# Summing a unit's two states on VectorE before TensorE adds them to the output

## The chip, the cores and the metric

The kernel runs on one NeuronCore of a Trainium2 chip. Its time is the device time of one execution in microseconds (us); lower is better. The engines named below are TensorE (PE in the profile, PEld for its weight loads), VectorE (DVE), ScalarE (ACT), GpSimd (POOL) and SyncE (SP), which here only issues transfers. All data of the part that is changed is float32.

## What is computed

A tower of three state-space blocks (k = 0, 1, 2) and one feed-forward block with attention, for 2048 tokens of width 192. The change is inside the recurrence of the three state-space blocks. For each of 384 channels d, each state n and each token t:

```
deltaA = exp(delta[..., None] * A)
dBu    = delta[..., None] * Bm[:, :, None, :] * u[..., None]
h[t]   = deltaA[t] * h[t-1] + dBu[t]
y      = einsum('bldn,bln->bld', h, Cm)     # sum over the states n of h * C
y      = y + u * D
```

Blocks 0 and 1 have 16 states, block 2 has 64.

## The kernel before

Channels lie on partitions: 384 channels are three tiles of 128 (j = 0, 1, 2). Tokens are cut into four chunks c of 512. States are taken in pairs. One **unit** is one pair of states of one channel tile in one chunk, so its data is two tiles of 128 partitions by 512 tokens. Three units in a row (j = 0, 1, 2 of the same pair) are called a **group** here. There are 4·8 = 32 groups in block 0, 32 in block 1 and 4·32 = 128 in block 2: 192 groups, 576 units.

Every engine has its own instruction stream, written out by hand, and waits on semaphores. For one unit v:

- TensorE, `drive(v)` (line 1090): four matmuls of 256 columns put delta·u·B for both states into PSUM. The trace records each 32-bit matmul as two instructions, so a unit has 8 rows of it. It waits until the scans of unit v-2 are done.
- ScalarE, `decay` (line 563): two exponentials of 128x512 give deltaA for both states. ScalarE also spreads B (line 582).
- VectorE (line 810): one scan of 128x512 for each of the two states. One input is in SBUF (`a_slot`), one in PSUM, and the result h goes to SBUF, to one of six slots of `h_slot` (`H_RING` = 6). It waits for `drive`, `decay`, and for the sum of unit v-6, which frees the slot.
- ScalarE, `carry` (line 570): after the third unit of a group it copies the last token's states aside; GpSimd waits for it.
- GpSimd (line 433): one multiplication of 128x1024, h times C in place, both inputs in SBUF. It does the three units of a group one after the other, then waits for the next `carry`. It sets semaphore `s_hc`.
- TensorE, `add_up(v)` (line 1106): for each of the two states one matmul of 512 columns with the identity as weights adds the product to the PSUM bank that holds y (four rows of the trace). It waits for `s_hc` and sets `s_ysum`. At the head of a chunk line 1103 first puts u·D there.

TensorE's order is `add_up(v - 5)`, `drive(v)`, `add_up(v - 4)`, `drive(v + 1)`, and so on (`SUM_LAG` = 5). At the end of each chunk VectorE's `take_y` (line 798) multiplies the summed y with the gate. Outside the recurrence there are projections, a convolution, the softplus of delta (lines 769 to 790, where VectorE and GpSimd's line 426 work together), a small scaling on VectorE (line 779, beside GpSimd's line 423), and at the end routing, attention and the feed-forward part (from about 2640 us of the span on).

Of the kernel before, what the change touches and what calls it, by code (L numbers as in the profile page):

```python
# [16 lines left out]
ALU = mybir.AluOpType  # L17
# [17 lines left out]
PAIR = 2  # L35
# [1 line left out]
Q0 = (0, BLOCK_Q[0], BLOCK_Q[0] + BLOCK_Q[1], sum(BLOCK_Q))  # L37
SB = CK // P
A_RING, H_RING, C_RING, D_RING = 4, 6, 4, 3
A_AHEAD, D_AHEAD, SUM_LAG = 3, 2, 5  # L40
NB = 3
KT_BLOCKS = L // P
A_LOG_MAX = 85.0
# [24 lines left out]
def build(nc, x, emb, norm_w, w_in, conv_w, conv_b, x_proj, dt_w, dt_b, a_log, d_skip, w_out, ffn, consts, out):  # L68


    with ExitStack() as ctx:
# [3 lines left out]
        def sem(name):  # L75
            return ctx.enter_context(nc.semaphore(name))
# [21 lines left out]
        ident = sb("ident", [P, P])  # L98
# [38 lines left out]
        h_slot = scratch[:, 0:NJ * L].rearrange("p (s n t) -> p s n t", s=H_RING, n=PAIR)  # L137
# [103 lines left out]
        s_scan = sem("s_scan")  # L241
        s_carry = sem("s_carry")
        s_hc = sem("s_hc")
        s_ysum = sem("s_ysum")
        s_y = sem("s_y")
        s_outproj = sem("s_outproj")
# [58 lines left out]
        def bn(b, rows=P):  # L305
            return bank[0:rows, b, :]
# [100 lines left out]
        def unit(k, v):  # L407
            q = v // NJ
            return Q0[k] * NJ + v, Q0[k] + q, q // (BLOCK_N[k] // PAIR), q % (BLOCK_N[k] // PAIR), v % NJ

        UNITS = [NJ * q for q in BLOCK_Q]
# [268 lines left out]
        def _(dve):  # L680
# [54 lines left out]
            for k in range(NB):  # L735
                n, R = BLOCK_N[k], BLOCK_R[k]
                norm_dve(k, 1e-5, norm_sb[:, k] if k < 2 else None)
                G = min(P, 2 * n)

                def convolve(c):  # L740

                    for j in range(NJ):
                        dve.wait_ge(s_xr, NJ * (NC * k + c) + j + 1)
                    for t in range(TAPS):
                        for j in range(NJ):
                            src, w = xr[:, j, c * CK + t:c * CK + t + CK], conv_w_sb[:, k, j, t:t + 1]
                            if t == 0:
                                ins = dve.tensor_scalar(u[:, j, ck(c)], src, w, None, ALU.mult)
                            else:

                                dve.wait_ge(s_tap, NJ * ((TAPS - 1) * (NC * k + c) + t - 1) + j + 1)
                                ins = dve.scalar_tensor_tensor(u[:, j, ck(c)], src, w, u[:, j, ck(c)], ALU.mult, ALU.add)  # L752
                            ins.then_inc(s_conv if t == TAPS - 1 else s_tap, 1)

                def stage_rows(c):

                    dve.wait_ge(s_bc_rows, NC * k + c + 1)
                    dve.tensor_copy(row_stage[0:G, c, :], bn(4 + c % 2, G)).then_inc(s_staged, 1)
                    dve.wait_ge(s_bt_in, NC * k + c + 1)
                    dve.tensor_copy(b_turned[:, SB * c:SB * c + SB, 0:n],  # L760
                                    bank[:, 3, 0:SB * n].rearrange("p (b n) -> p b n", b=SB)).then_inc(s_bt, 1)

                def log1p(c):

                    if c < 2:
                        dve.wait_ge(s_relu_exp, 2 * k + c + 1)
                    dve.wait_ge(s_ln, NC * k + c + 1)
                    v, w = soft[:, :, ck(c)], dtu[:, :, ck(c)]
                    link(dve.tensor_scalar(v, v, 1.0, 1.0, ALU.add, ALU.subtract))
                    link(dve.tensor_tensor(w, w, v, ALU.subtract))  # L770
                    dve.tensor_tensor(delta[:, :, ck(c)], delta[:, :, ck(c)], w, ALU.add).then_inc(s_delta, 1)  # L771

                for c in range(NC):
                    convolve(c)
                    if c >= 2:
                        stage_rows(c - 2)
                dve.wait_ge(s_spread, NC * (k + 1))
                for j in range(NJ):
                    dve.tensor_scalar(diag[:, j, :], ident[:], vec_sb[:, 1, k, j:j + 1], None, ALU.mult).then_inc(s_diag, 1)
                dve.memset(state[:], 0.0)  # L780
                stage_rows(2)
                stage_rows(3)
                log1p(0)
                log1p(1)
                dve.wait_ge(s_a_mat, k + 1)
                dve.tensor_scalar(a_sb[k][:], a_sb[k][:], -1.0, None, ALU.mult).then_inc(s_a_ready, 1)
                for c in (2, 3):

                    dve.wait_ge(s_exp, NC * k + c + 1)
                    ins = dve.tensor_tensor(delta[:, :, ck(c)], delta[:, :, ck(c)], soft[:, :, ck(c)], ALU.add)  # L790
                link(ins)
                log1p(2)
                log1p(3)

                def take_y(c):

                    dve.wait_ge(s_ysum, NJ * (Q0[k] + (c + 1) * (n // PAIR)))
                    dve.tensor_tensor(gate[:, :, ck(c)], bank[:, 0:3, :], gate[:, :, ck(c)], ALU.mult).then_inc(s_y, 1)

                for v in range(UNITS[k]):  # L800
                    at, _, c, pair, j = unit(k, v)
                    b0 = BU_BANKS[at % 2]
                    bu = bank[:, b0:b0 + 2, :].rearrange("p b (t n) -> p n (b t)", n=PAIR)
                    dve.wait_ge(s_bu, at + 1)
                    if at >= H_RING:
                        dve.wait_ge(s_ysum, at - H_RING + 1)
                    for i in range(PAIR):
                        state_n = PAIR * pair + i
                        dve.wait_ge(s_a, PAIR * at + i + 1)
                        dve.tensor_tensor_scan(h_slot[:, at % H_RING, i, :], a_slot[:, at % A_RING, i, :], bu[:, i, :],  # L810
                                               state[:, j, state_n:state_n + 1], ALU.mult, ALU.add).then_inc(s_scan, 1)
                    if c and (pair, j) == (1, 1):
                        take_y(c - 1)
                take_y(NC - 1)
                for c in range(NC):
                    dve.wait_ge(s_outproj, NC * k + c + 1)
                    first, second = OUT_BANKS[c]
                    dve.tensor_tensor(resid[:, :, ck(c)], resid[:, :, ck(c)], bank[0:CH, first:second + 1:second - first, :],
                                      ALU.add).then_inc(s_resid, 1)
# [18 lines left out]
            for i in range(2):  # L838
                ins = dve.tensor_scalar(yw[0:CH, i, :], yw[0:CH, i, :], ffn_vec[:, 0, i:i + 1], ffn_vec[:, 1, i:i + 1],
                                        ALU.mult, ALU.add)  # L840
# [97 lines left out]
        def _(pe):  # L938
# [9 lines left out]
            for c in range(NC):  # L948
                for i in range(2):
                    for t in range(CK // P):  # L950
# [3 lines left out]
                        ins = pe.transpose(bank[0:CH, 2 * c + i, t * P:(t + 1) * P], tok_rows[:, b, i * CH:(i + 1) * CH], ident[:])  # L954
# [39 lines left out]
            for k in range(NB):  # L994
# [32 lines left out]
                for c in range(NC):  # L1027
# [6 lines left out]
                    for j in range(NJ):  # L1034
                        ins = pe.matmul(bn(4 + c % 2, M), w_x_sb[k][:, j, 0:M], u[:, j, ck(c)], start=j == 0, stop=j == NJ - 1)  # L1035
                    ins.then_inc(s_bc_rows, 1)
                    if k == 2:
                        if c:
                            pe.wait_ge(s_bt, NC * k + c)
                        for j in range(NJ):  # L1040
                            ins = pe.matmul(bn(3, 1), w_x_sb[k][:, j, G:G + 1], u[:, j, ck(c)], start=j == 0, stop=j == NJ - 1)
# [14 lines left out]
                    for b in range(SB):  # L1056
                        for j in range(NJ):
                            ins = pe.matmul(bank[:, 3, b * n:(b + 1) * n], u[:, j, c * CK + b * P:c * CK + (b + 1) * P], w_x_sb[k][:, j, 0:n],  # L1058
                                            start=j == 0, stop=j == NJ - 1)
# [35 lines left out]
                def add_up(v):  # L1095

                    at, _, c, pair, j = unit(k, v)
                    last = pair == n // PAIR - 1
                    if (pair, j) == (0, 0):
                        if k + c:  # L1100
                            pe.wait_ge(s_y, NC * k + c)
                        for m in range(NJ):
                            pe.matmul(bn(m), diag[:, m, :], u[:, m, ck(c)], start=True, stop=False, skip_group_check=True)  # L1103
                    pe.wait_ge(s_hc, at + 1)
                    for i in range(PAIR):
                        ins = pe.matmul(bn(j), ident[:], h_slot[:, at % H_RING, i, :], start=False, stop=last and i == PAIR - 1,  # L1106
                                        skip_group_check=True)
                    ins.then_inc(s_ysum, 1)

                for c in range(2):  # L1110
                    for j in range(NJ):
# [1 line left out]
                for v in range(UNITS[k]):  # L1113
                    _, _, c, pair, j = unit(k, v)
# [41 lines left out]
            for b in range(KT):  # L1156
                ins = pe.transpose(bank[:, 4 + b // 4, (b % 4) * P:(b % 4 + 1) * P],
                                   prob_wide[:, b].rearrange("p e m -> p (e m)"), ident[:])
# [25 lines left out]
            for c in range(NC):  # L1184
                for i in range(2):
                    ins = pe.matmul(bn(2 * c + i, CH + i), width_mask_b[:, i * CH:(i + 1) * CH + i], chosen[:, ck(c)],
                                    start=True, stop=True)
# [214 lines left out]
```

## Time and profile before

| what | us |
|---|---|
| median of three runs | 3608.29 (3606.6 to 3612.28) |
| profiled execution | 3615.78 |
| its span, first to last instruction | 3614.0 |
| TensorE busy in it | 3323.2 |
| VectorE busy in it | 2316.1 |
| GpSimd busy in it | 1482.3 |
| mean granted TensorE clock, as a share of full | 0.936 |

The span is one profiled execution. "Busy" is the time in which an engine has at least one instruction running. In a timeline row the first number is the start in us from the start of the span, the second the duration; where rows are merged (x3), the duration is from the start of the first to the end of the last. An instruction's record can begin some hundredths of a microsecond before the one ahead of it on the same engine ends.

### The profile page before, as it was taken

How to read it: one execution, taken by the hardware profiler on the slowest of the kernel's cores; microseconds unless marked ns; L12 is line 12 of the kernel's file. 1: busy time of each engine (PE TensorE's matmuls, PEld its weight loads, DVE VectorE, ACT ScalarE, POOL GpSimd, SP SyncE). 2: the span in 40 equal slices, each digit the busy share in tenths (PEclk: the TensorE clock that was granted, in tenths of full speed). 3: DMA queues.
4: the chain of work that ended last, by engine and by line, in shares of the span. 5: the costliest groups of instructions: out<-in, count | busy, mean ns of one | idle time of the engine just before them, and what ended most of it. 6: DMA issues, size and time to landing. Idle time of an engine off the chain costs nothing.

```text
span 3614.0 us, 35355 instructions
## 1 busy us (share of the span) xinstructions
PE 3323.2 (92%) x11946; PEld 1827.1 (51%) x11946; DVE 2316.1 (64%) x2465; ACT 1903.1 (53%) x3696; POOL 1482.3 (41%) x649
## 2 busy tenths in 40 slices
PE   5799998799998799999999999999975799899998
PEld 2466663466653466666666666666633222222223
DVE  4566665576655477767776777677655688788821
ACT  2475543565533566656665666566413156555640
POOL 1255660265550266666665666566613000000000
PEclk9699999799998799999999999999986599999999
DMA  3112110122110112212221212121111300100000
GB/s 41 25 41 47 44 39 1 24 47 47 47 30 3 27 47 52 48 47 53 50 50 47 53 48 52 47 53 48 34 33 45 113 9 6 26 9 5 0 1 18
DMA packets 73331, 131.78 MB, mean 36 GB/s; under 512 B 10908, under 2 KB 18079, under 8 KB 73184
## 3 DMA queue, kind: packets, MB, share of 16 engines
q1 hardware_dynamic: 70720, 122.02, 14.3%
q0 software_dynamic: 2464, 7.87, 1.2%
q8 instruction: 85, 1.39, 0.2%
q14 instruction: 62, 0.51, 0.0%
HBM read 117.92 MB, written 11.80 MB: 36 GB/s over the span
## 4 chain that ended last, share of the span: by engine, by line
PE 83%; DVE 8%; issue 3%; ACT 2%; DMA 2%; SPq 1%; POOL 0%; ACTq 0%; DVEq 0%; POOLq 0%
PE bank L1106 27%; PE bank L1090 27%; PE bank L1222 5%; PE bank L1251 4%; PE bank L1235 4%; PE bank L1125 2%; PE bank L1058 2%; PE bank L1341 2%; PE bank L1004 2%; PE bank L1103 1%; PE bank L1292 1%; DVE region L752 1%; DVE region L770 1%; DVE scratch L810 1%; PE bank L1035 1%
## 5 line engine op out<-in xcount | busy, mean ns | idle before, releaser
L810 DVE TENSOR_TENSOR_SCAN scratch<-stack,state,bank 128x512 f32<-128x512 f32 x1152 | 1410.4, 1267 | 670.3 <-PE bank L1090 640.3
L1090 PE MATMUL bank<-region,scratch 128*128 128x256 f32 x4608 | 1099.9, 381 | 47.7 <-ACT region L582 42.8
L1090 PEld LDWEIGHTS bank<-region,scratch 128*128 128x128 f32 x4608 | 877.6, 191 | 416.9 <-issue 308.8
L1106 PE MATMUL bank<-scratch,ident 128*128 128x512 f32 x2304 | 1080.9, 592 | 0.0
L563 ACT ACTIVATE stack<-region,a 128x512 f32<-128x512 f32 x1152 | 765.9, 713 | 433.4 <-DVE scratch L810 433.3
L433 POOL TENSOR_TENSOR scratch<-scratch,c_row 128x1024 f32<-128x1024 f32 x288 | 671.2, 2360 | 439.4 <-ACT state L570 439.4
L433 POOL TENSOR_TENSOR scratch<-scratch,weights 128x1024 f32<-128x1024 f32 x288 | 671.3, 2361 | 324.9 <-ACT state L570 324.9
L1106 PEld LDWEIGHTS bank<-scratch,ident 128*128 128x128 f32 x2304 | 435.1, 189 | 321.1 <-issue 289.4
L883 DVE TENSOR_REDUCE b_turned<-bank 128x1 f32<-128x512 f32 x768 | 478.9, 683 | 134.6 <-PE bank L1222 133.8
L582 ACT ACTIVATE region<-ident,b_turned 128x128 f32<-128x128 f32 x1536 | 508.7, 399 | 0.0
L662 ACT ACTIVATE scratch<-bank 128x1024 f32<-128x1024 f32 x384 | 373.3, 1021 | 236.3 <-PE bank L1251 235.9
L1222 PE MATMUL bank<-region,stack 96*128 96x512 bf16 x512 | 194.6, 429 | 38.1 <-DMA stack<-qk_parts 33.4
L570 ACT ACTIVATE state<-scratch 128x6 f32<-128x6 f32 x192 | 40.6, 212 | 344.9 <-DVE scratch L810 344.9
L1235 PE MATMUL bank<-scratch,region 128*32 128x512 f32 x1536 | 207.3, 616 | 0.4 <-ACT scratch L662 0.4
L314 POOL DMA_DIRECT2D stack<-qk_parts x8 | 5.5, 682 | 421.0 <-ACT scratch L662 421.0
L1251 PE MATMUL bank<-stack,region 99*128 (+1 forms) x512 | 158.9, 398 | 13.6 <-DMA stack<-c_row 11.6
L1004 PE MATMUL bank<-region,weights 96*128 96x512 f32 x288 | 142.5, 658 | 0.0
L1222 PEld LDWEIGHTS bank<-region,stack 96*128 (+1 forms) x512 | 43.7, 102 | 191.3 <-DVE b_turned L883 113.3
L423 POOL TENSOR_TENSOR region<-region,scratch 128x1536 f32<-128x1536 f32 x6 | 20.4, 3424 | 270.7 <-ACT scratch L511 270.7
L426 POOL TENSOR_TENSOR region<-region 128x1536 f32<-128x1536 f32 x12 | 48.2, 4013 | 151.2 <-DVE region L771 151.2
L1004 PEld LDWEIGHTS bank<-region,weights 96*128 96x128 f32 x288 | 60.7, 213 | 76.8 <-issue 76.8
L1222 PE MATMUL bank<-scratch,stack 96*128 96x512 bf16 x256 | 90.7, 402 | 6.3 <-DMA stack<-qk_parts 3.6
(194 smaller groups left out, 1893.1 us busy)
## 6 DMA issues: line engine op xcount, KB each, us to landing
c_row<-c_rows SPq DMA_DIRECT2D x96, 512.0 KB, 4.9
weights<-c_rows SPq DMA_DIRECT2D x96, 512.0 KB, 5.0
qk_parts<-scratch SPq DMA_DIRECT2D x12, 384.0 KB
qk_parts<-region SPq DMA_DIRECT2D x12, 384.0 KB
stack<-qk_parts POOLq DMA_DIRECT2D x8, 384.0 KB, 3.8
region<-qk_parts SPq DMA_DIRECT2D x1, 1536.0 KB, 9.4
stack<-qk_parts SPq DMA_DIRECT2D x4, 384.0 KB, 12.0
scratch<-qk_parts POOLq DMA_DIRECT2D x1, 1536.0 KB, 9.7
```

Source lines behind the costliest of these rows:

```text
L433: pool.tensor_tensor(h, h, c_slot[pair_at % C_RING], ALU.mult).then_inc(s_hc, 1)
L563: act.activation(a_slot[:, at % A_RING, i, :], delta[:, j, ck(c)], ACT.Exp, scale=a_sb[k][:, j, state_n:state_n + 1]).then_inc(s_a, 1)
L582: ins = act.activation(b_diag[pair_at % D_RING][:, b, :, i], ident[:], ACT.Copy, scale=b_turned[:, SB * c + b, state_n:state_n + 1])
L662: act.activation(p_slot[:, 2 * (kt % 2) + half], bank[:, 2 * half:2 * half + 2, :], ACT.Exp).then_inc(f_p, 1)
L810: dve.tensor_tensor_scan(h_slot[:, at % H_RING, i, :], a_slot[:, at % A_RING, i, :], bu[:, i, :], state[:, j, state_n:state_n + 1], ALU.mu ...
L883: dve.tensor_reduce(max_part[:, m // 4, m % 4:m % 4 + 1], bank[:, 5 + m % MAX_RING, :], AX_X, ALU.max).then_inc(f_mred, 1)
L1004: ins = pe.matmul(bn(b), w_in_sb[:, i, m * P:(m + 1) * P], xn[:, i, ck(c)], start=i == 0, stop=i == 1)
L1090: ins = pe.matmul(bank[:, BU_BANKS[at % 2] + b // 2, b % 2 * (P * PAIR):(b % 2 + 1) * (P * PAIR)], dtu_turned[:, c % 2, b, j * P:(j + 1) * P],
L1106: ins = pe.matmul(bn(j), ident[:], h_slot[:, at % H_RING, i, :], start=False, stop=last and i == PAIR - 1, skip_group_check=True)
L1222: pe.matmul(bank[:, 5 + m % MAX_RING, :], q_stack[0:KR, q_cols(c, head, P, qt * P)], k_stack[g % 2][0:KR, head, r * CK:(r + 1) * CK], star ...
L1235: ins = pe.matmul(bank[32 * h:32 * h + 32, 4, :], v_sb[:, kt, HG * g + h, :], p_slot[:, 2 * (kt % 2) + h // 2, h % 2, :], start=kt == 0, s ...
L1251: ins = pe.matmul(bank[:, h, :], k_stack[g % 2][0:KR + 3, h, kt * P:(kt + 1) * P], q_stack[0:KR + 3, q_cols(c, h, CK)], start=True, stop=True)
```

## The change

VectorE gets one more instruction per unit, `fold_pair`: it adds the second state's product to the first state's, in place in the slot, once GpSimd's multiplication of that unit is done. Both inputs and the output are in SBUF. In VectorE's stream the fold of unit v-4 stands behind the two scans of unit v; the last four folds of a block stand at its end. TensorE's `add_up` waits for the fold instead of the multiplication and issues one matmul in place of two. Its place moves by one unit (`SUM_LAG` 5 to 6), and `take_y` moves by one unit with it.

```diff
-A_AHEAD, D_AHEAD, SUM_LAG = 3, 2, 5
+A_AHEAD, D_AHEAD, FOLD_LAG, SUM_LAG = 3, 2, 4, 6
...
+                def fold_pair(v):
+
+                    at = unit(k, v)[0]
+                    dve.wait_ge(s_hc, at + 1)
+                    dve.tensor_tensor(h_slot[:, at % H_RING, 0, :], h_slot[:, at % H_RING, 0, :], h_slot[:, at % H_RING, 1, :],
+                                      ALU.add).then_inc(s_folded, 1)
+
...
-                    if c and (pair, j) == (1, 1):
+                    if v >= FOLD_LAG:
+                        fold_pair(v - FOLD_LAG)
+                    if c and (pair, j) == (1, 2):
                         take_y(c - 1)
+                for v in range(UNITS[k] - FOLD_LAG, UNITS[k]):
+                    fold_pair(v)
...
-                    pe.wait_ge(s_hc, at + 1)
-                    for i in range(PAIR):
-                        ins = pe.matmul(bn(j), ident[:], h_slot[:, at % H_RING, i, :], start=False, stop=last and i == PAIR - 1,
-                                        skip_group_check=True)
-                    ins.then_inc(s_ysum, 1)
+                    pe.wait_ge(s_folded, at + 1)
+                    pe.matmul(bn(j), ident[:], h_slot[:, at % H_RING, 0, :], start=False, stop=last,
+                              skip_group_check=True).then_inc(s_ysum, 1)
```

VectorE's stream in the steady part of a block, before. The rows are scans of the units; the names in brackets are the semaphores waited for (`s_bu` is `drive`, `s_a` is `decay`, `s_ysum` the sum that frees the slot):

```order
L810 SCALAR_TENSOR_TENSOR scratch<-stack,state,bank 128x512 [waits s_a,s_ysum,s_bu]
L810 SCALAR_TENSOR_TENSOR scratch<-stack,state,bank 128x512 [waits s_a]
L810 SCALAR_TENSOR_TENSOR scratch<-stack,state,bank 128x512 [waits s_a,s_ysum,s_bu]
L810 SCALAR_TENSOR_TENSOR scratch<-stack,state,bank 128x512 [waits s_a]
L810 SCALAR_TENSOR_TENSOR scratch<-stack,state,bank 128x512 [waits s_a,s_ysum,s_bu]
```

VectorE's stream at the same place now (the scans have become line 818, the fold is line 805):

```order
L805 TENSOR_TENSOR scratch<-scratch 128x512 [waits s_hc]
L818 SCALAR_TENSOR_TENSOR scratch<-stack,state,bank 128x512 [waits s_a,s_ysum,s_bu]
L818 SCALAR_TENSOR_TENSOR scratch<-stack,state,bank 128x512 [waits s_a]
L805 TENSOR_TENSOR scratch<-scratch 128x512 [waits s_hc]
L818 SCALAR_TENSOR_TENSOR scratch<-stack,state,bank 128x512 [waits s_a,s_ysum,s_bu]
```

A fold, with a wait for GpSimd's multiplication of four units earlier, now stands between every two pairs of scans.

TensorE's stream in the steady part of a block, before:

```order
L1106 MATMUL bank<-scratch,ident 128x512 [waits s_hc]
L1106 MATMUL bank<-scratch,ident 128x512
L1090 MATMUL bank<-region,scratch 128x256 [waits s_b_diag,s_scan]
L1090 MATMUL bank<-region,scratch 128x256 x3
L1106 MATMUL bank<-scratch,ident 128x512 [waits s_hc]
```

TensorE's stream now (`drive` has become line 1102, `add_up` line 1117):

```order
L1117 MATMUL bank<-scratch,ident 128x512 [waits s_folded]
L1102 MATMUL bank<-region,scratch 128x256 [waits s_b_diag,s_scan]
L1102 MATMUL bank<-region,scratch 128x256 x3
L1117 MATMUL bank<-scratch,ident 128x512 [waits s_folded]
L1102 MATMUL bank<-region,scratch 128x256 [waits s_b_diag,s_scan]
```

One of the two matmuls per unit is gone, and the wait in front of it is for VectorE's fold, no longer for GpSimd.

## Rows read from the trace of the kernel before

**Rows 1.** The page: busy time of each engine, then its costliest groups of instructions.

```profile
PE 3323.2 (92%) x11946; PEld 1827.1 (51%) x11946; DVE 2316.1 (64%) x2465; ACT 1903.1 (53%) x3696; POOL 1482.3 (41%) x649
...
L810 DVE TENSOR_TENSOR_SCAN scratch<-stack,state,bank 128x512 f32<-128x512 f32 x1152 | 1410.4, 1267 | 670.3 <-PE bank L1090 640.3
```

**Rows 2.** Stretch of block 2 without a chunk's end: busy (instructions), clock, DMA.

```profile
core 0: us, PE busy (x) PEld busy (x) DVE busy (x) ACT busy (x) POOL busy (x), PEclk, DMA share, GB/s
1300.00:1600.00 300.00, 300.00 (x1046) 197.59 (x1045) 213.19 (x174) 188.14 (x435) 202.84 (x87) 1.00 0.22 51
```

**Rows 3.** Timeline of one group: PE, DVE, ACT, POOL (start, duration, idle before).

```profile
258.31 1.88 PE L1106 MATMUL bank<-scratch,ident 128*128 128x512 f32 x4
260.02 1.90 PE L1090 MATMUL bank<-region,scratch 128*128 128x256 f32 x8
261.76 1.88 PE L1106 MATMUL bank<-scratch,ident 128*128 128x512 f32 x4
...
261.96 2.45 DVE L810 TENSOR_TENSOR_SCAN scratch<-stack,state,bank 128x512 f32<-128x512 f32 x2 [1.00 <-PE bank L1090]
265.41 2.45 DVE L810 TENSOR_TENSOR_SCAN scratch<-stack,state,bank 128x512 f32<-128x512 f32 x2 [1.00 <-PE bank L1090]
...
267.89 0.21 ACT L570 ACTIVATE state<-scratch 128x6 f32<-128x6 f32 x1 [1.52 <-DVE scratch L810]
...
257.83 6.99 POOL L433 TENSOR_TENSOR scratch<-scratch,weights 128x1024 f32<-128x1024 f32 x3 [3.35 <-ACT state L570]
268.18 2.36 POOL L433 TENSOR_TENSOR scratch<-scratch,weights 128x1024 f32<-128x1024 f32 x1 [3.36 <-ACT state L570]
```

**Rows 4.** VectorE: ten scans in a row; an addition with two SBUF inputs (min/median/max ns).

```profile
187.99 11.82 DVE L810 TENSOR_TENSOR_SCAN scratch<-stack,state,bank 128x512 f32<-128x512 f32 x10 [9.99 <-ACT stack L563]
...
L931 DVE TENSOR_TENSOR resid<-resid,scratch x8: 686/686/689, 3541.0 to 3608.3; 96x512 f32<-96x512 f32 x8
```

**Rows 5.** Softplus of block 0: VectorE and GpSimd instructions, both with two SBUF inputs.

```profile
L770 DVE TENSOR_TENSOR region<-region,scratch x12: 1759/3046/4353, 148.3 to 1245.3; 128x1536 f32<-128x1536 f32 x12
L426 POOL TENSOR_TENSOR region<-region x12: 3428/3812/5049, 152.0 to 1251.5; 128x1536 f32<-128x1536 f32 x12
...
148.32 1.76 DVE L770 TENSOR_TENSOR region<-region,scratch 128x1536 f32<-128x1536 f32 x1
151.95 3.82 POOL L426 TENSOR_TENSOR region<-region 128x1536 f32<-128x1536 f32 x1 [36.51 <-DVE region L771]
153.04 4.35 DVE L770 TENSOR_TENSOR region<-region,scratch 128x1536 f32<-128x1536 f32 x1
159.19 1.75 DVE L790 TENSOR_TENSOR region<-region,scratch 128x1536 f32<-128x1536 f32 x1
159.26 4.97 POOL L426 TENSOR_TENSOR region<-region 128x1536 f32<-128x1536 f32 x1 [3.49 <-DVE region L771]
159.19 6.66 DVE L790 TENSOR_TENSOR region<-region,scratch 128x1536 f32<-128x1536 f32 x2
```

**Rows 6.** Block 0, before the recurrence: two GpSimd instructions in a row beside VectorE.

```profile
108.63 3.42 POOL L423 TENSOR_TENSOR region<-region,scratch 128x1536 f32<-128x1536 f32 x1 [84.65 <-ACT scratch L511]
112.02 3.42 POOL L423 TENSOR_TENSOR region<-region,scratch 128x1536 f32<-128x1536 f32 x1
109.86 2.27 DVE L779 TENSOR_SCALAR diag<-ident,vec_sb 128x128 f32<-128x128 f32 x1
112.06 3.47 DVE L779 TENSOR_SCALAR diag<-ident,vec_sb 128x128 f32<-128x128 f32 x1
```

**Rows 7.** End of a chunk in block 0: VectorE's last instruction, TensorE's first after it.

```profile
285.46 1.73 DVE L798 TENSOR_TENSOR region<-bank,region 128x1536 f32<-128x1536 f32 x1
...
287.25 4.41 PE L1103 MATMUL bank<-region,diag 128*128 128x512 f32 x6 [3.76 <-DVE region L798]
```

**Rows 8.** Attention: TensorE's gaps (in brackets), then the stretches after six such gaps.

```profile
2869.78 1.03 PE L1251 MATMUL bank<-stack,region 99*128 x2 [2.05 <-DMA stack<-c_row]
2921.14 0.60 PE L1251 MATMUL bank<-stack,region 99*128 x2 [1.99 <-DMA stack<-c_row]
3023.80 0.61 PE L1251 MATMUL bank<-stack,region 99*128 99x512 bf16 x2 [1.56 <-DMA stack<-c_row]
...
2869.70:2877.00 7.30, 7.21 (x26) 2.44 (x27) 4.36 (x7) 3.98 (x4) 0.00 (x0) 0.68 0.01 2
2921.10:2926.00 4.90, 4.86 (x18) 1.80 (x22) 3.27 (x5) 3.12 (x4) 0.00 (x0) 0.65 0.00 0
2971.70:2978.00 6.30, 6.21 (x22) 1.84 (x22) 3.92 (x6) 3.98 (x4) 0.00 (x0) 0.63 0.00 0
3023.80:3028.00 4.20, 4.20 (x12) 1.61 (x13) 2.58 (x4) 2.29 (x3) 0.00 (x0) 0.59 0.00 0
3133.30:3138.00 4.70, 4.65 (x14) 1.75 (x14) 2.91 (x5) 2.57 (x3) 0.00 (x0) 0.64 0.00 0
3183.80:3190.00 6.20, 6.15 (x24) 2.07 (x25) 3.96 (x6) 3.98 (x4) 0.00 (x0) 0.72 0.00 0
```

**Rows 9.** The gap before block 0's output projection; stretches after it and after rows 7's gap.

```profile
562.10 2.39 PE L1125 MATMUL bank<-region,w_out_sb 128*96 128x512 f32 x5 [1.85 <-DVE region L798]
...
562.00:570.00 8.00, 7.90 (x19) 3.11 (x20) 3.52 (x4) 3.17 (x3) 0.00 (x0) 1.00 0.00 0
...
287.00:290.40 3.40, 3.15 (x4) 1.51 (x5) 0.20 (x1) 0.51 (x2) 0.00 (x0) 0.50 0.74 142
```

More of the change, by code:

```diff
@@ L243, in build @@
         s_hc = sem("s_hc")
+        s_folded = sem("s_folded")
         s_ysum = sem("s_ysum")
```

## The prediction

> **What bounds the kernel now.** I read the page first: TensorE is busy for 92% of the span, VectorE for 64%, and the scans' idle time is put down almost wholly to TensorE's `drive` matmuls (640.3 of 670.3 us) [rows 1]. Then a stretch of block 2 that has no chunk's end: TensorE is busy in all of its 300 us at the full clock, and VectorE does 174 scans there, which is 87 units, so a unit costs 300 / 87 = 3.45 us [rows 2]. The timeline gives the parts: four rows of `add_up` begin at 258.31 and `drive` at 260.02, so the sum takes 1.71 us; from 260.02 to the next sum at 261.76 are 1.74 us; together 3.45. VectorE scans for 2.45 us and then waits 1.00 us for TensorE, unit after unit [rows 3]. So the recurrence is bound by TensorE, and a group of three units takes 10.35 us. There are 192 groups: 1987 us of the 3614.
>
> What GpSimd does matters for what follows: three multiplications in 6.99 us, 2.36 us each, then 3.35 us of rest until `carry` [rows 3].
>
> **What the change takes away.** One of two summing matmuls per unit: 1.71 / 2 = 0.86 us. TensorE would need 0.86 + 1.74 = 2.60 us a unit, 7.8 us a group. Were TensorE still the bound, that would be 2.55 us less per group and 490 us in all; VectorE becomes late first.
>
> **What it adds on VectorE.** A 128x512 addition with two SBUF inputs. The nearest row is one of 96x512, 0.69 us [rows 4]. Ten scans in a row take 11.82 us, the last one 1.25, so one scan costs (11.82 - 1.25) / 9 = 1.17 us and records overlap by about 0.08 [rows 4]. A unit's two scans then cost 2.45 - 0.08 = 2.37 us and the fold 0.69 - 0.08 = 0.61: 2.98 us a unit, 8.94 a group, if nothing holds the fold up. TensorE's new chain agrees: fold ends 0.69 after it starts, 0.06 us until TensorE starts (285.46 + 1.73 = 287.19 to 287.25) [rows 7], 0.86 for the sum, 1.94 from the first `drive` matmul to the scan (260.02 to 261.96) [rows 3]: 3.55 us, and VectorE reaches that scan 0.61 + 2.37 + 0.61 = 3.59 us after the fold began. The slack is 0.04 us. So without any contention a group would take 8.94 us.
>
> **What holds the fold up.** GpSimd's multiplication and the fold both have two SBUF inputs, which no VectorE instruction of the recurrence has now. The softplus shows what such a pair does. The same VectorE addition of 128x1536 takes 1.76 us alone and 4.35 when it starts at 153.04 inside a GpSimd instruction that runs from 151.95 to 155.77: it ends at 157.39, 1.62 us after GpSimd's end. In the other direction, GpSimd's instruction that starts at 159.26, 0.07 us after VectorE's of 159.19, takes 4.97 us where the shortest takes 3.43; it ends at 164.23, 3.29 after VectorE's end at 160.94, and VectorE's second addition ends at 165.85, again 1.62 after that. Over twelve instances line 770 goes from 1.76 to 4.35 [rows 5]. So the two exclude each other for their whole working time; only about 0.14 us of start-up overlaps (1.76 - 1.62, 3.43 - 3.29). The Trainium skill says the same of the shared SBUF port pair (SBUF — State Buffer, section "SBUF: two separate sides"): it is an exclusive lock that the first to start gets for the whole instruction, not a bandwidth that is split. Were it split, the fold would cost little more than alone and the group would stay near 8.94 us; the trace agrees with the lock.
>
> Does a waiting fold get in between two GpSimd instructions of a burst? A small VectorE scaling of 128x128 (one SBUF tile as input) that started at 109.86 beside two GpSimd instructions in a row (108.63 and 112.02, 3.42 us each) ended at 112.13, just behind the first one's end at 112.05. The next such scaling, begun at 112.06, 0.04 us after the second GpSimd instruction, waited 3.47 us until that one had ended [rows 6]. So a waiting instruction is let in at a boundary, and of two new ones the earlier start wins.
>
> **A group, step by step.** Time 0 is the start of fold F1, which stands behind the group's third pair of scans.
> - F1 ends at 0.69 (working from 0.14). The scans had ended at 0.08; GpSimd starts 0.32 later (267.86 to 268.18, through `carry`) [rows 3], at 0.40, and gets the port at 0.69. It has 2.36 - 0.13 = 2.23 us of work: end 2.92.
> - GpSimd's second instruction starts 0.04 before that, at 2.88 (three take 6.99, so one step is 2.32) [rows 3]. VectorE's scans run from 0.61 to 2.98, and fold F2 starts at 2.98, 0.10 us later than GpSimd. GpSimd holds the port until 2.88 + 2.36 = 5.24.
> - F2 works from 5.24 and ends at 5.79. GpSimd's third gets the port at 5.78 and ends at 8.01. VectorE's scans: 5.71 to 8.08. Fold F3 starts at 8.08, and GpSimd has nothing left: F3 is free.
> - The third scans run from 8.69 to 11.06. There the next group's F1 begins.
>
> So a group takes 11.06 us, not 10.35: +0.71 us, and 192 times that is +136 us. One fold in three is blocked, for 2.26 us. The scans wait only 0.10 us behind GpSimd's phase, but the outcome is the same if F2 gets in first: then F3 meets the third multiplication.
>
> **The clock.** In that schedule TensorE has done its last `drive` (0.69 + 0.06 + 0.86 + 1.74 = 3.35) and waits for F2 until 5.85: a gap of 2.5 us in every group. Before the change TensorE has no idle time in the steady stretch [rows 2]. In attention, gaps of 1.56 to 2.05 us stand before line 1251, and each of the six stretches after such gaps has a granted clock of 0.59 to 0.72: (1 - 0.65) x 2 x 4.90 = 3.4 us at 1.2 GHz instead of 2.4 after the one at 2921 [rows 8]. In the recurrence the gap of 3.76 us [rows 7] brought 3.4 us at 0.50; but after a gap of 1.85 us the clock stayed at 1.00 [rows 9]. So bounds: from never to after each group's gap; I take 7 in 10, nearer to attention since 2.5 us is longer than all of its gaps there. 3.4 us at half speed lose up to 1.7 us of TensorE work, and the sum and `drive` that follow the gap have no slack (5.85 + 0.86 + 1.94 = 8.65, the scan wants 8.69). The fall may begin up to 1.5 us late, when part of that work is done; I take 1.2 us, between 0 and 1.7. 0.7 x 1.2 x 192 = +161 us.
>
> **Edits at nothing.** `SUM_LAG` 6 keeps the sum of unit v-6 ahead of `drive(v)`, as the six slots need; the fold of v-4 asks for a multiplication that ended at least one group step before. A chunk's end (12 of them) keeps its chain sum, `take_y`, u·D, sum, `drive`; the one matmul less and the one fold more are within 0.2 us. ScalarE needs 188 of 300 us [rows 2] and stays hidden. I put these at 0, with ±10 us.
>
> **The sum.** 3614 + 136 + 161 = 3911 us of span. The profiled execution took 3615.78, the median of the runs is 3608.29, 7.5 less: 3608 + 297 = 3905 us.
>
> **Rivals.**
> 1. *The clock does not fall.* The order of the blocking is as above, the gap of 2.5 us does as little as that of rows 9: 3608 + 136 = 3744 us.
> 2. *The fold gets in every time*, and the change is a gain. GpSimd starts only 0.10 us ahead of F2; if it asks for the port later in a burst than I infer from one pair of rows [rows 6], each fold slips between two multiplications. 2.23 + 0.61 = 2.84 us of port per unit fit into 2.98. A group takes 8.94 us: -1.41 x 192 = -271 us, 3337 us. It decides at those 0.10 us; for it speaks that they are few, against it that waits for TensorE only make folds later, and that a single lost race starts the long chain.
> 3. *Mixed.* Half of the groups block and half do not: (0.71 - 1.41) / 2 x 192 = -67, plus half of the clock's 161: 3608 + 14 = 3622, within about 3500 to 3750.
> 4. *A burst cannot be broken.* F2 then waits for all three multiplications, which end at 0.69 + 2.23 + 2 x 2.32 = 7.56; F2 ends at 8.11, the scans run 8.03 to 10.40, F3 starts at 10.40, scans to 13.38. +3.03 us a group, 582 us, 4190; with the clock (a gap of 4.8 us in each group, up to 1.7 us) up to 4520. The Trainium skill has a rule that could do this (GPSIMD Engine Reference, the warning "Consecutive Pool instructions are not a barrier between Q7 cores"): each core goes on to the next instruction as soon as its share is done, so the port might never be free between two. The row of 109.86 speaks against it: that instruction was let in [rows 6].
>
> **How the numbers follow.** Blocking with the clock falling 0.57 (own range 3800 to 4100), blocking without it 0.15, all folds slip in 0.16, mixed 0.08, burst unbroken 0.04. The prediction is the first, 3905 us. The range of 3500 to 4150 holds the first two and nearly all of the mixed case, and leaves out the 0.16 and the 0.04: 2 in 10. A measurement of this kernel tells about 0.2%, 7 us, from no change. Faster by more: 0.16 and 0.05 of the mixed case, 0.21. Within: 0.01. Slower: 0.78.
>
> **What would show each step.** In the new profile, line 805 should have a minimum near 0.69 us and every third instance near 2.9 us or more; GpSimd's line 433 some instances above 2.36, where it waits for F1 or F2; scans per 100 us in block 2's steady part 50 to 54 (6 per 11.06 us is 54, with the clock's 0.84 us a group 50), against 58 now; the granted clock in the recurrence well below 1.00, with TensorE idle about 2.5 us per group behind line 805. Wrong would be: fold durations all near 0.7 (rival 2), or near 5 (rival 4), or gaps in TensorE without a lower clock (rival 1).

## The result

| | before | changed |
|---|---|---|
| median of three runs, us | 3608.29 | 3848.60 (3844.76 to 3851.09) |
| span of the profiled execution, us | 3614.0 | 3849.3 |
| mean granted TensorE clock | 0.936 | 0.903 |

The ratio is 1.066, with a 95% interval of 1.0640 to 1.0681: the change costs 240 us. The forecast was 3905 (3500 to 4150), slower.

The page of the changed kernel, first the engines and then the groups of the recurrence (columns as in [rows 1]):

```profile
PE 3086.3 (80%) x10794; PEld 1660.4 (43%) x10794; DVE 3022.8 (79%) x3041; ACT 1900.0 (49%) x3696; POOL 1585.0 (41%) x649
...
L818 DVE TENSOR_TENSOR_SCAN scratch<-stack,state,bank 128x512 f32<-128x512 f32 x1152 | 1407.6, 1263 | 227.1 <-PE bank L1102 196.4
L1102 PE MATMUL bank<-region,scratch 128*128 128x256 f32 x4608 | 1217.0, 411 | 48.6 <-ACT region L583 41.1
...
L805 DVE TENSOR_TENSOR scratch<-scratch 128x512 f32<-128x512 f32 x576 | 785.0, 1364 | 0.0
```

TensorE has become idler (92% to 80%), VectorE busier by 706.7 us. Scans take what they took (1410.4 us before, 1407.6 now). The added busy time is line 805, the fold: 785.0 us for 576 of them (their records overlap the scans' a little), 1.36 us each, twice what such an addition needs. `drive` has the same matmuls with a longer mean, 411 ns against the 381 of the kernel before:

```profile
L1090 PE MATMUL bank<-region,scratch 128*128 128x256 f32 x4608 | 1099.9, 381 | 47.7 <-ACT region L582 42.8
```

The fold's own view (min/median/max in ns) and GpSimd's multiplication, which took 2.36 us before:

```profile
L805 DVE TENSOR_TENSOR scratch<-scratch x576: 656/668/2839, 193.5 to 2862.0; 128x512 f32<-128x512 f32 x192
...
L434 POOL TENSOR_TENSOR scratch<-scratch,c_row x288: 2331/2481/2813, 190.9 to 2834.5; 128x1024 f32<-128x1024 f32 x144
```

Counted in the trace, 387 of the 576 folds take at most 0.70 us and 189 between 2.61 and 2.84, with nothing between: about one of the three in every group is blocked. One group on the timeline, first VectorE and GpSimd, then TensorE:

```profile
1405.45 0.67 DVE L805 TENSOR_TENSOR scratch<-scratch 128x512 f32<-128x512 f32 x1
1406.04 2.44 DVE L818 TENSOR_TENSOR_SCAN scratch<-stack,state,bank 128x512 f32<-128x512 f32 x2
1408.40 2.80 DVE L805 TENSOR_TENSOR scratch<-scratch 128x512 f32<-128x512 f32 x1
1411.12 2.44 DVE L818 TENSOR_TENSOR_SCAN scratch<-stack,state,bank 128x512 f32<-128x512 f32 x2
1413.48 0.66 DVE L805 TENSOR_TENSOR scratch<-scratch 128x512 f32<-128x512 f32 x1
1414.15 2.45 DVE L818 TENSOR_TENSOR_SCAN scratch<-stack,state,bank 128x512 f32<-128x512 f32 x2
1416.52 0.67 DVE L805 TENSOR_TENSOR scratch<-scratch 128x512 f32<-128x512 f32 x1
...
1405.86 2.48 POOL L434 TENSOR_TENSOR scratch<-scratch,weights 128x1024 f32<-128x1024 f32 x1 [3.52 <-ACT state L571]
1405.86 4.79 POOL L434 TENSOR_TENSOR scratch<-scratch,weights 128x1024 f32<-128x1024 f32 x2 [3.52 <-ACT state L571]
1408.30 2.35 POOL L434 TENSOR_TENSOR scratch<-scratch,weights 128x1024 f32<-128x1024 f32 x1
1410.61 2.80 POOL L434 TENSOR_TENSOR scratch<-scratch,weights 128x1024 f32<-128x1024 f32 x1
...
1407.13 1.90 PE L1102 MATMUL bank<-region,scratch 128*128 128x256 f32 x8
1411.25 1.12 PE L1117 MATMUL bank<-scratch,ident 128*128 128x512 f32 x2 [2.22 <-DVE scratch L805]
```

These are the rows that answer to [rows 3]. F1 starts at 1405.45, F2 at 1408.40, F3 at 1413.48, the next F1 at 1416.52: 11.07 us for the group. GpSimd's second multiplication starts at 1408.30, 0.10 us ahead of F2. F2 takes 2.80 us and ends at 1411.20, 0.55 us after GpSimd's second multiplication (1405.86 + 4.79 = 1410.65). GpSimd's third shows 2.80 us because it waits for F2 in turn. TensorE stands still for 2.22 us.

In the next group the clock falls. Timeline of TensorE, then VectorE:

```profile
1422.32 1.37 PE L1117 MATMUL bank<-scratch,ident 128*128 128x512 f32 x2 [2.22 <-DVE scratch L805]
1423.48 3.38 PE L1102 MATMUL bank<-region,scratch 128*128 128x256 f32 x8
...
1424.55 0.66 DVE L805 TENSOR_TENSOR scratch<-scratch 128x512 f32<-128x512 f32 x1
1426.90 2.45 DVE L818 TENSOR_TENSOR_SCAN scratch<-stack,state,bank 128x512 f32<-128x512 f32 x2 [1.69 <-PE bank L1102]
```

The eight rows of `drive` take 3.38 us where they took 1.90, and the scans behind it start 1.69 us late. Two neighbouring stretches of about a group each (busy columns, then the granted clock) show the level:

```profile
1411.25:1422.30 11.05, 8.58 (x30) 5.45 (x30) 11.04 (x10) 6.47 (x15) 7.54 (x4) 1.00 0.13 47
1422.30:1434.00 11.70, 9.99 (x30) 6.57 (x30) 10.01 (x9) 5.92 (x14) 6.50 (x3) 0.85 0.13 45
```

(1 - 0.85) x 2 x 11.70 = 3.5 us of the second were at 1.2 GHz.

**Where the 235 us of span went.** Taking the start of every sixth scan in both traces gives the length of 189 groups (the first scan of one group to that of the next):

| groups | before, us each | changed, us each | difference |
|---|---|---|---|
| 88 blocked, full clock | 10.35 | 11.07 | +63 |
| 77 blocked, clock fallen | 10.35 | 12.69 | +180 |
| 9 just after a chunk's end | 10.35 | 8.94 | -13 |
| 9 with a chunk's end | 20.1 | 20.7 | +6 |
| 6 at the head of a block | | | -4 |

The last group of each block is not in the table. The sum is 232; the recurrences as a whole, first scan to last, grew from 2065.6 to 2301.4 us, 235.8. The rest of the kernel took 1548.4 us before and 1547.9 now. Taken by cause, 165 x 0.72 = 119 us are the blocked fold and 77 x 1.62 = 125 us the clock; the other rows of the table take about 11 back.

### The profile page after: what moved, and what is told of

It is laid out like the page before. It is cut to its first block and busy times, and to the rows that moved or that the text cites. A ratio compares the mean times of both kernels' runs of the same rounds, so it can differ in the third digit from the quotient of the medians.

```text
span 3849.3 us, 33627 instructions
## 1 busy us (share of the span) xinstructions
PE 3086.3 (80%) x10794; PEld 1660.4 (43%) x10794; DVE 3022.8 (79%) x3041; ACT 1900.0 (49%) x3696; POOL 1585.0 (41%) x649
## 5 line engine op out<-in xcount | busy, mean ns | idle before, releaser
L818 DVE TENSOR_TENSOR_SCAN scratch<-stack,state,bank 128x512 f32<-128x512 f32 x1152 | 1407.6, 1263 | 227.1 <-PE bank L1102 196.4
L1102 PE MATMUL bank<-region,scratch 128*128 128x256 f32 x4608 | 1217.0, 411 | 48.6 <-ACT region L583 41.1
L1102 PEld LDWEIGHTS bank<-region,scratch 128*128 128x128 f32 x4608 | 951.4, 207 | 454.6 <-issue 318.5
L1117 PE MATMUL bank<-scratch,ident 128*128 128x512 f32 x1152 | 656.8, 653 | 468.9 <-DVE scratch L805 459.8
L434 POOL TENSOR_TENSOR scratch<-scratch,weights 128x1024 f32<-128x1024 f32 x288 | 726.0, 2546 | 474.5 <-ACT state L571 474.5
L434 POOL TENSOR_TENSOR scratch<-scratch,c_row 128x1024 f32<-128x1024 f32 x288 | 720.3, 2527 | 425.0 <-ACT state L571 425.0
L805 DVE TENSOR_TENSOR scratch<-scratch 128x512 f32<-128x512 f32 x576 | 785.0, 1364 | 0.0
L1117 PEld LDWEIGHTS bank<-scratch,ident 128*128 128x128 f32 x1152 | 194.0, 201 | 682.0 <-DVE scratch L805 659.5
L1261 PE MATMUL bank<-stack,region 99*128 (+1 forms) x512 | 156.4, 392 | 13.0 <-DMA stack<-c_row 11.2
```

The costliest lines, as they stand in the source:

```text
L434: pool.tensor_tensor(h, h, c_slot[pair_at % C_RING], ALU.mult).then_inc(s_hc, 1)
L805: dve.tensor_tensor(h_slot[:, at % H_RING, 0, :], h_slot[:, at % H_RING, 0, :], h_slot[:, at % H_RING, 1, :], ALU.add).then_inc(s_folded, 1)
L1102: ins = pe.matmul(bank[:, BU_BANKS[at % 2] + b // 2, b % 2 * (P * PAIR):(b % 2 + 1) * (P * PAIR)], dtu_turned[:, c % 2, b, j * P:(j + 1) * P],
L1117: pe.matmul(bn(j), ident[:], h_slot[:, at % H_RING, 0, :], start=False, stop=last, skip_group_check=True).then_inc(s_ysum, 1)
L1261: ins = pe.matmul(bank[:, h, :], k_stack[g % 2][0:KR + 3, h, kt * P:(kt + 1) * P], q_stack[0:KR + 3, q_cols(c, h, CK)], start=True, stop=True)
```

## The experiments

Two theories stood against each other. The **port theory** is that of the prediction: fold and multiplication exclude each other, and TensorE's wait for the blocked fold lowers its clock. The **work theory**: VectorE simply has more to do and the way from scan to sum is longer by one engine; port and clock are incidental. All lines below are of kernels made from the changed one; each was timed against the kernel before on the same chip.

### One SBUF input against two

Both kernels have the fold between the two scans of a unit. They differ in one operand. The first passes `bu[:, 1, :]`, which lies in PSUM, but doesn't use it; the second reads it as the fold's second input, so its sums are not those wanted. The last four folds of a block keep two SBUF inputs in both.

```diff
-                def fold_pair(v):
+                def fold_pair(v, psum=None):
...
                     for i in range(PAIR):
+                        if i == 1 and v >= FOLD_LAG:
+                            fold_pair(v - FOLD_LAG, bu[:, 1, :])
...
-                    if v >= FOLD_LAG:
-                        fold_pair(v - FOLD_LAG)
```

In the second kernel alone:

```diff
-                    dve.tensor_tensor(h_slot[:, at % H_RING, 0, :], h_slot[:, at % H_RING, 0, :], h_slot[:, at % H_RING, 1, :],
+                    dve.tensor_tensor(h_slot[:, at % H_RING, 0, :], h_slot[:, at % H_RING, 0, :], h_slot[:, at % H_RING, 1, :] if psum is None else psum,
```

The fold between the scans, with its two SBUF inputs:

> The fold of unit v-4 stands between the two scans of unit v instead of behind them; all else is as in the changed kernel. It is the partner of the run with a PSUM input. Port theory (fold and GpSimd's multiplication exclude each other): the fold is now 1.2 us nearer to the start of GpSimd's burst, so two folds of a group meet a multiplication (one for about 1.6 us, one for about 2.2 us) instead of one; a group takes about 12.3 us, the kernel 3608 + 2.0 x 192 = about 3990 us, up to 4150 with the clock. Work theory (the loss is VectorE's added work and the longer way from scan to sum, wherever it stands): as the changed kernel, 3849 us within 20.

Measured: 3962.20 us, ratio 1.0979 (1.0958 to 1.1001).

The same with one input in PSUM:

> As the run with the fold between the scans, but the fold's second input is read from PSUM (the drive term of the current unit) instead of the slot's second half in SBUF, so the values are not the sum wanted; size, place, waits and output are the same. Port theory: with one SBUF input the fold never meets GpSimd, each takes about 0.69 us, GpSimd's multiplications stay at 2.36 us, a group takes 8.94 us: 3337 us, within 40. Work theory: the same time as with the SBUF input, since VectorE does the same work.

Measured: 3314.00 us, ratio 0.9185 (0.9167 to 0.9203). The groups of instructions in 300 us of block 2 show the fold, first with two SBUF inputs and then with one in PSUM:

```profile
L805 DVE TENSOR_TENSOR scratch<-scratch 128x512 f32<-128x512 f32 x73 | 128.1, 1755 | 0.0
```

```profile
L434 POOL TENSOR_TENSOR scratch<-scratch,weights 128x1024 f32<-128x1024 f32 x51 | 119.2, 2369 | 40.5 <-ACT state L571 40.5
...
L805 DVE TENSOR_TENSOR scratch<-scratch,bank 128x512 f32<-128x512 f32 x99 | 65.8, 664 | 0.0
```

One operand's place decides over 648 us. The work, the engine, the waits and the size are the same; the fold goes from 1.76 to 0.66 us, the multiplication stays at 2.37. The group takes 8.83 us. The work theory falls with this pair, which it wanted equal. The first of the two came out slightly below its expected 3990: apart from the heads of blocks and the groups with or just behind a chunk's end, its groups took 11.5 to 13.4 us, and the median was 12.44.

### A multiplication that starts behind the fold

```diff
+                    if v >= 2:
+                        pool.wait_ge(s_folded, at - 1)
                     h = h_slot[:, at % H_RING]
                     pool.tensor_tensor(h, h, c_slot[pair_at % C_RING], ALU.mult).then_inc(s_hc, 1)
```

> The changed kernel, and GpSimd waits before the multiplication of unit v until the fold of unit v-2 is done, so that each multiplication starts right behind a fold and runs beside the two scans that follow it. Port theory: 2.36 us of multiplication fit beside 2.37 us of scans, folds take about 0.7 us, a group takes 9.0 to 9.4 us: 3608 - 1.15 x 192 = about 3390 us (3350 to 3430), TensorE's gaps of 2.5 us and the low clock go. Work theory: a wait more can only cost, 3849 us or slower. If GpSimd needs more than 0.1 us to start behind the fold, one fold in each unit is held up for that little time.

Measured: 3359.69 us, ratio 0.9306 (0.9288 to 0.9324). One wait more on GpSimd makes the changed kernel 489 us faster, and 249 us faster than the one before, leaving nothing out. VectorE and GpSimd on the timeline:

```profile
1509.71 0.77 DVE L807 TENSOR_TENSOR scratch<-scratch 128x512 f32<-128x512 f32 x1
1510.40 2.44 DVE L820 TENSOR_TENSOR_SCAN scratch<-stack,state,bank 128x512 f32<-128x512 f32 x2
1512.77 0.70 DVE L807 TENSOR_TENSOR scratch<-scratch 128x512 f32<-128x512 f32 x1
...
1510.56 2.36 POOL L436 TENSOR_TENSOR scratch<-scratch,weights 128x1024 f32<-128x1024 f32 x1 [0.63 <-DVE scratch L807]
1513.54 2.36 POOL L436 TENSOR_TENSOR scratch<-scratch,weights 128x1024 f32<-128x1024 f32 x1 [0.63 <-DVE scratch L807]
```

The fold ends at 1510.48, GpSimd starts at 1510.56 and is done at 1512.92; the next fold, begun at 1512.77, is held for a few hundredths. The steady groups take 9.07 us.

### TensorE kept busy through its wait

`zeros` is a tile of zeros in SBUF that VectorE fills once at the start.

```diff
+                    if j == 2:
+                        for _ in range(2):
+                            pe.matmul(bn(j), zeros[:], u[:, j, ck(c)], start=False, stop=False, skip_group_check=True)
                     pe.wait_ge(s_folded, at + 1)
```

> The changed kernel, and TensorE issues two extra 128x512 matmuls with zero weights (1.7 us) ahead of the sum of each third unit, in the gap in which it waits for the blocked fold. If the lower clock after the gap costs time: the granted clock in the recurrence stays near 1.00, all groups take 11.07 us, the 77 long ones of about 12.6 us go: 3849 - 119 = about 3730 us. If the clock is only a companion of the wait and TensorE has slack: 3849 us, within 10, or slower by what the extra matmuls cost where there is no gap.

Measured: 3730.49 us, ratio 1.0327 (1.0303 to 1.0351). Adding 384 useless matmuls makes the changed kernel 118 us faster. TensorE's timeline, and the steady 300 us of block 2 with the clock behind the busy times:

```profile
1508.86 1.88 PE L1124 MATMUL bank<-region,zeros 128*128 128x512 f32 x4
1511.25 1.12 PE L1126 MATMUL bank<-scratch,ident 128*128 128x512 f32 x2 [0.51 <-DVE scratch L808]
...
1400.00:1700.00 300.00, 275.79 (x914) 166.70 (x915) 291.70 (x240) 171.31 (x396) 198.75 (x79) 0.99 0.19 46
```

In the changed kernel that stretch has 0.93. No group above 11.2 us is left except those with a chunk's end: 162 take 11.08. The fold is blocked as before. The 118 us are what the table leads one to expect: the 125 us of the clock come back, and the nine groups behind a chunk's end, which had no wait to fill, grow from 8.94 to 9.85 us, 8 us in all.

### Each half of the change alone

TensorE's half:

```diff
-                    pe.wait_ge(s_folded, at + 1)
+                    pe.wait_ge(s_hc, at + 1)
...
-                    if v >= FOLD_LAG:
-                        fold_pair(v - FOLD_LAG)
```

> TensorE's half of the change alone: one summing matmul per unit, no fold at all, so the second state of each pair is left out of y. TensorE needs 0.86 + 1.74 = 2.60 us a unit and stays the bound: 7.8 us a group, 3608 - 490 = 3118 us. If another engine takes over before that (VectorE's scans 2.37, GpSimd's burst of 7.0 plus the carry, ScalarE about 2.4 us a unit), the group is longer than 7.8 us, up to 8.4, and the time up to 3235 us.

Measured: 3114.23 us, ratio 0.8635 (0.8616 to 0.8653), with groups of 7.77 us.

VectorE's half:

```diff
-                    pe.matmul(bn(j), ident[:], h_slot[:, at % H_RING, 0, :], start=False, stop=last,
-                              skip_group_check=True).then_inc(s_ysum, 1)
+                    pe.matmul(bn(j), ident[:], h_slot[:, at % H_RING, 0, :], start=False, stop=False,
+                              skip_group_check=True)
+                    pe.matmul(bn(j), zeros[:], h_slot[:, at % H_RING, 1, :], start=False, stop=last,
+                              skip_group_check=True).then_inc(s_ysum, 1)
```

> VectorE's half alone: the fold as in the changed kernel, but TensorE still issues two matmuls per unit, the second with zero weights. Port and clock theory: F2 is blocked as before, and behind it come 1.71 us of sums instead of 0.86 with no slack, so the group is 11.07 + 0.8 = 11.9 us or more without a fall of the clock; TensorE's gap shrinks to about 1 us, so the clock falls less often: 3608 + 1.55 x 192 = about 3905 us (3880 to 4000). Work theory (TensorE's 10.35 us per group hide most of a fold of 0.69 us): 3608 to 3700 us.

Measured: 3901.90 us, ratio 1.0816 (1.0786 to 1.0847); one of its four timings was 5740.70 us, which no trace here covers and which stays unexplained, and the other three lie between 3897.79 and 3904.11. The group takes 11.93 us. TensorE's wait in it, and the steady stretch:

```profile
1512.37 1.12 PE L1123 MATMUL bank<-scratch,ident 128*128 128x512 f32 x2 [1.31 <-DVE scratch L808]
...
1400.00:1700.00 300.00, 267.11 (x906) 168.59 (x905) 267.74 (x227) 163.65 (x380) 190.68 (x76) 1.00 0.20 44
```

So the fold costs 295 us if TensorE gets nothing for it, and the second matmul gives back 53 us (3901.90 to 3848.60), not 490. One matmul less brings 0.86 us at the one place where it is on the path (11.93 to 11.07), 142 us over the 165 groups. Most of that is lost again: with the longer wait of 2.22 instead of 1.31 us the clock falls, 125 us. With a wait of 1.31 us in the steady groups the clock was at 1.00 in all 174 groups between the heads of blocks and the chunk's ends.

### Who gets the port

```diff
+                    if at:
+                        pool.wait_ge(s_hc, at)
                     h = h_slot[:, at % H_RING]
                     pool.tensor_tensor(h, h, c_slot[pair_at % C_RING], ALU.mult).then_inc(s_hc, 1)
```

> The changed kernel, and GpSimd waits for its own last multiplication before it starts the next, which moves the start from 0.04 us ahead of that end to 0.05 to 0.1 us behind it. The blocked fold lost by 0.10 us. If the earlier start decides who gets the port, a shift of more than 0.10 us lets the fold in each time: groups near 9.0 to 9.3 us, 3350 to 3410 us. If the shift is smaller, or if GpSimd is preferred whatever the start, nothing changes: 3849 us, within 15.

Measured: 3800.22 us, four runs from 3720.10 to 3809.55, too far apart for an interval. Neither of the two outcomes that were written down. GpSimd's start moved by 0.12 us, from 0.04 us ahead of the end of its last multiplication to 0.08 behind it. Two folds of one group, F2 and F3, with the multiplications that start beside them:

```profile
1510.25 0.67 DVE L807 TENSOR_TENSOR scratch<-scratch 128x512 f32<-128x512 f32 x1
...
1513.29 2.83 DVE L807 TENSOR_TENSOR scratch<-scratch 128x512 f32<-128x512 f32 x1
...
1510.27 2.87 POOL L436 TENSOR_TENSOR scratch<-scratch,c_row 128x1024 f32<-128x1024 f32 x1
...
1513.21 2.35 POOL L436 TENSOR_TENSOR scratch<-scratch,c_row 128x1024 f32<-128x1024 f32 x1
```

At 1510.25 F2 is 0.02 us ahead and runs free, and GpSimd takes 2.87 us. At 1513.21 GpSimd is 0.08 us ahead of F3 and keeps its 2.35, and F3 takes 2.83. The prediction named this case: if F2 gets in first, F3 meets the third multiplication, and the group is about as long. Of the close races in the whole trace F2 won 95 and lost 59, F3 won 6 and lost 89.

The earlier start wins in both of these, but not always. In 249 cases a fold and a multiplication start within 0.15 us of each other. GpSimd got ahead in all 148 in which its record starts 0.044 us or more before the fold's, and the fold in the other 101. In 13 of these GpSimd's record starts first as well, by up to 0.042 us. One of them, where GpSimd starts 0.04 us earlier and still waits:

```profile
2566.93 0.67 DVE L807 TENSOR_TENSOR scratch<-scratch 128x512 f32<-128x512 f32 x1
2566.89 2.94 POOL L436 TENSOR_TENSOR scratch<-scratch,weights 128x1024 f32<-128x1024 f32 x1
```

So the line between the two outcomes lies at GpSimd 0.043 us ahead by the records, not at equal starts. Whether the records of the two engines are off against each other by that much, or the fold is let in first, is not shown. In block 2, 20 groups took 8.9 to 9.9 us and nearly all others 11.1 to 12.9.

## Why the prediction was right, and where it was off

1. **TensorE's bound and what the matmul would free.** 7.8 us a group and 490 us were forecast; TensorE's half alone gave 7.77 us and 492 us (3606.64 to 3114.23).
2. **VectorE's cost without contention.** 8.94 us a group. The nine groups behind a chunk's end, where GpSimd's burst is over before the group begins, took 8.94; the PSUM variant 8.83. The rival in which every fold gets in was priced at 3337 us, and the two kernels without the collision stand around it, at 3314 and 3360.
3. **Exclusion, let in at a boundary, earlier start wins.** All three were read from a few rows of the softplus and of one scaling [rows 5, 6]. F2 was blocked, F1 and F3 free, in 174 of the 189 groups, and the steps came in time: F2 was forecast at 2.98 us after F1 and started at 2.95, F3 at 8.08 and 8.03, the next F1 at 11.06 and 11.07. GpSimd's lead at F2, the 0.10 us on which the forecast hung, was 0.087 to 0.109 us in the 173 close races of the changed kernel's trace, all lost by the fold. What the Trainium skill says of the port pair (SBUF — State Buffer, "SBUF: two separate sides"), a lock that the first to start keeps, is what the traces show where GpSimd leads by 0.044 us or more; below that the last experiment's records show the fold ahead. So "the earlier start wins" was right to within 0.04 us, and the lead was large enough for it.
4. **The unbroken burst.** No fold took more than 2.84 us, so none waited for more than one multiplication.
5. **The clock.** The mechanism and the place were right, the size was not: 0.7 x 1.2 x 192 = 161 us were forecast. It fell in 77 of 165 blocked groups, not in 7 of 10, and each fall cost 1.62 us, not 1.2: 125 us. The gap was forecast at 2.5 us and was 2.22, since the rows of sum and `drive` ahead of it run for 2.86 us (1406.17 to 1409.03), not 2.60. The frequency had been taken from attention's gaps [rows 8]; here a gap of 2.22 us brings the fall about every second time. This term is off by 36 us of the 57 by which the forecast was too high. Within the sum, the too small cost of a fall and its too high frequency partly cancel: 0.7 x 192 = 134 falls were counted and 77 occurred.
6. **What was not forecast.** Behind each chunk's end one group is free of the collision. 9 x (11.07 - 8.94) = 19 us were counted as blocked and were not.

What stays open is why one gap of 2.22 us lowers the clock and the next does not; the runs show how often, not on what it depends. Whether GpSimd and VectorE contend through a port, rather than through something else that only two SBUF inputs use, is not separated by these runs. They show that the second SBUF input is what matters.

## What to carry to other kernels

Before an element-wise step is moved to VectorE, look at where its inputs lie and what GpSimd does at that time: an addition of 0.67 us with two SBUF inputs costs up to 2.8 us beside GpSimd's multiplications of 2.36 us, and the same with one input in PSUM costs 0.66. When two such engines must both work, order them with a semaphore (multiplication beside the scans, fold between) rather than let them race: that one wait turned 240 us lost into 249 us gained. And when the former bottleneck engine starts to wait for another, check its clock as well, since 125 of the 240 us came from there.

## What was not expected of the hardware

The race between fold and multiplication is decided by hundredths of a microsecond. The changed kernel loses it at the same place in 174 of 189 groups; with GpSimd 0.12 us later, the same kernel wanders between groups of 9 and of 12.8 us, and its runs between 3720 and 3810 us. The line between the two outcomes lay at GpSimd 0.043 us ahead, not at equal starts. TensorE waiting 1.31 us in each steady group of 11.93 kept its full clock, 2.22 us in 11.07 lost it in 77 of 165 groups, and 384 matmuls with zero weights were worth 118 us. That wait needed no real work, only matmuls in it.
